# A recommendation tower on eight cores: twelve picked tables in place of ten, and grams of two samples

### What is the reference?

```python
e = jnp.stack([tbl_f[ids[:, f]] for f in range(26)], axis=1)          # 26 tables, rows of 128 fp32
combined = jnp.concatenate([dense[:, None, :], e], axis=1)            # (2048, 27, 128)
inter = jnp.einsum('bfd,bgd->bfg', combined, combined)                # a gram of each sample
iu, ju = jnp.triu_indices(27, k=1)
h = jnp.concatenate([dense, inter[:, iu, ju], dense], axis=1)         # (2048, 607)
h = jnp.maximum(h @ W_top1 + b_top1, 0.0)                             # 512
h = jnp.maximum(h @ W_top2 + b_top2, 0.0)                             # 256
y = h @ W_top3                                                        # 1
```

### What was edited?

Tables 3 and 7 (1250 rows, 10 parts) are picked too, so 12 are picked and 14 gathered; the rings hold 3 high parts and 7 raw tables, the seventh in the memory of the turned grams. Table 4 in order becomes the third uncut one. The last low part is made in two halves. Gram units 0 to 5 take two samples a matmul (16 matmuls), units 6 and 7 one (32 matmuls), each unit in one bank, four banks in turn; each of the last two is copied by one engine. ScalarE packs half of each tile. The dense rows' layer is computed for all 256 samples at once, half of it ahead of the grams and half around the first z; layer 1 and layer 2 are split by blocks among other work. Warm-up and spacer memsets are fewer.

```diff
-PICKED = [1, 4, 5, 8, 10, 14, 15, 17, 19, 20]
+PICKED = [1, 4, 5, 8, 10, 14, 15, 17, 19, 20, 3, 7]
-UNCUT = [0, 8]
+UNCUT = [0, 4, 8]
-HIGH_RING, LOW_RING, RAW_RING = 4, 3, 8
+HIGH_RING, LOW_RING, RAW_RING = 3, 3, 7
-GROUP_CUTS = [0, 3, 6, 8]
+GROUP_CUTS = [0, 3, 6, 7]
+ALONE_FROM = 6
-WARM_UP = [5, 9]
+WARM_UP = [5, 2]
-SPACED_FROM = 1
+SPACED_FROM = 3
...
             def gram(n):
-                if n >= 2:
-                    for taken in gram_taken.values():
-                        pe.wait_ge(taken, n - 1)
+                if n >= GRAM_RING:
+                    wait_gram_taken(n - GRAM_RING)
                 for q in range(UNIT_QUADS):
-                    at = (n * UNIT_QUADS + q) * QUAD
-                    four = xt[:, at:at + QUAD, :]
-                    last = nc.tensor.matmul(p_gram[:, n % 2, q, 0:QUAD * COLS],
-                                            four.rearrange("p s f -> p (s f)"), four[:, :, 1:1 + COLS],
-                                            start=True, stop=True)
+                    at = q * POSITIONS if n >= ALONE_FROM else q * 2 * POSITIONS
+                    count = 1 if n >= ALONE_FROM else 2
+                    for s in range(0, QUAD, count):
+                        first = (n * UNIT_QUADS + q) * QUAD + s
+                        some = xt[:, first:first + count, :]
+                        last = nc.tensor.matmul(p_unit[32 * s:32 * (s + count), n % GRAM_RING, at:at + count * COLS],
+                                                some.rearrange("p s f -> p (s f)"), some[:, :, 1:1 + COLS],
+                                                start=True, stop=True)
                 last.then_inc(gram_ready, 1)
...
-            def layer1_dense(c):
...
-                for m in range(L1_BLOCKS):
-
-                    nc.tensor.matmul(p_out[:, m // 2, (m % 2) * P:(m % 2 + 1) * P], wd[:, m * P:(m + 1) * P],
-                                     dense_t[:, c * P:(c + 1) * P], start=(m % 2 == 0), stop=False,
-                                     skip_group_check=True)
+            def layer1_dense(m):
...
+                nc.tensor.matmul(p_out[:, m // 2, m % 2 * ROWS_PER_CORE:(m % 2 + 1) * ROWS_PER_CORE],
+                                 wd[:, m * P:(m + 1) * P], dense_t[:], start=(m % 2 == 0), stop=False,
+                                 skip_group_check=True)
...
             pick(9)
             transpose(1, 1)
+            pick(10)
+            transpose(1, 2)
+            pick(11)
+            layer1_dense(0)
+            layer1_dense(1)
+            transpose(2, 0)
...
             gram(0)
             gram(1)
-            transpose(1, 2)
+            transpose(2, 1)
+            transpose(2, 2)
             wait_share_taken(1)
             gram(2)
             gram(3)
-            transpose(2, 0)
-            transpose(2, 1)
-            transpose(2, 2)
-            layer1_dense(0)
             wait_share_taken(2)
             gram(4)
             gram(5)
+            layer1_dense(2)
             transpose_z(0, 0)
             transpose_z(0, 1)
-            layer1(0)
+            layer1_dense(3)
+            layer1(0, 0)
             transpose(3, 0)
             transpose(3, 1)
+            layer1(0, 1)
             transpose(3, 2)
+            layer1(0, 2)
             wait_share_taken(3)
             gram(6)
             gram(7)
 
-            layer1_dense(1)
-            layer2(0)
+            layer1(0, 3)
+            layer2(0, 0)
+            layer2(0, 1)
             transpose_z(1, 0)
             transpose_z(1, 1)
+            layer2(0, 2)
+            layer2(0, 3)
+            layer1(1, 0)
+            layer1(1, 1)
             layer3(0)
-            layer1(1)
-            layer2(1)
+            layer1(1, 2)
+            layer1(1, 3)
+            for m in range(L1_BLOCKS):
+                layer2(1, m)
             layer3(1)
```

More of the change, by code:

```diff
@@ L25 @@
 PAIRS = N // 2
-PICK_ROWS = ROWS[PICKED[0]]
-PARTS = -(-PICK_ROWS // P)
-assert N % 2 == 0 and all(ROWS[f] == PICK_ROWS for f in PICKED)
-UNCUT = [0, 8]
+PARTS_OF = [-(-ROWS[f] // P) for f in PICKED]
+PARTS, SMALL_PARTS = max(PARTS_OF), min(PARTS_OF)
+assert N % 2 == 0 and all(PARTS_OF[u] == PARTS_OF[u + 1] for u in range(0, N, 2))
+assert set(PARTS_OF) == {PARTS, SMALL_PARTS}
+UNCUT = [0, 4, 8]
 CUT = [u for u in range(N) if u not in UNCUT]
 HOT_RING = 2
-HIGH_RING, LOW_RING, RAW_RING = 4, 3, 8
+HIGH_RING, LOW_RING, RAW_RING = 3, 3, 7
 POSITIONS = 32
@@ L132, in build @@
         grams = sb("grams", [P, TILES, COLS, QUADS], fp32)
-        turned = sb("turned", [P, TILES, COLS, POSITIONS], fp32)
+        last_place = sb("last_place", [P, TILES * COLS * POSITIONS], fp32)
+        turned = last_place[:].rearrange("p (c f r) -> p c f r", c=TILES, f=COLS)
+        tab_raw = ([raw_places[:, n, :, :] for n in range(RAW_RING - 1)]
+                   + [last_place[:, 0:PARTS * DIM].rearrange("p (k d) -> p k d", k=PARTS)])
         packed = sb("packed", [P, TILES, len(CHUNKS), P], fp32)
@@ L137, in build @@
         wd_raw = sb("wd_raw", [P, 2, HIDDEN1], fp32)
-        wd = sb("wd", [P, HIDDEN1], fp32)
         w2s = sb("w2s", [P, L1_BLOCKS, HIDDEN2], fp32)
         small = sb("small", [P, CONSTS], fp32)
+        small_rows = sb("small_rows", [P, SMALL_PARTS], fp32)
+        less = sb("less", [P, 1], fp32)
         spacer = sb("spacer", [P, -(-SPACERS // QUARTERS), SPACER], fp16)
@@ L159, in build @@
         IN_GRAMS = 4
+        p_unit = p_gram[:].rearrange("p c (b q) s -> p (c b) (q s)", b=2)
+        GRAM_RING = 4
         p_l2 = [[p_gram[:, 0, 4 * b + c, :] for b in range(L2_BLOCKS)] for c in range(TILES)]
         p_y = [p_gram[0:1, 0, TILES + c, :] for c in range(TILES)]
+        p_l1 = [[p_out[:, m // 2, (m % 2 * TILES + c) * P:(m % 2 * TILES + c + 1) * P] for m in range(L1_BLOCKS)]
+                for c in range(TILES)]
         gather_ids_loaded, ids_loaded = sem("gather_ids_loaded"), sem("ids_loaded")
@@ L177, in build @@
         gram_taken = {"act": sem("gram_taken_act"), "dve": sem("gram_taken_dve")}
-        turned_ready, packed_ready = sem("turned_ready"), sem("packed_ready")
+        turned_ready, packed_ready = [[sem(f"{of}{half}") for half in range(HALVES)]
+                                      for of in ("turned_ready", "packed_ready")]
         wd_added = sem("wd_added")
         l1_ready, l2_ready, l3_ready = sem("l1_ready"), sem("l2_ready"), sem("l3_ready")
-        h1_taken = {"act": sem("h1_taken_act"), "dve": sem("h1_taken_dve")}
+        h1_taken = [[sem(f"h1_taken{c}_{bank}") for bank in range(2)] for c in range(TILES)]
         h2_taken = [[sem(f"h2_taken{c}_{b}") for b in range(L2_BLOCKS)] for c in range(TILES)]
         y_ready, y_stored = sem("y_ready"), sem("y_stored")
-        TRANSPOSES = [("ids", 0, "act"), ("top", 0, "act"), ("dense", 0, "act"),
+        TRANSPOSES = [("ids", 4, "act"), ("ids", 5, "act"), ("top", 0, "act"), ("dense", 0, "act"),
                       (0, 0, "act"), (0, 1, "act"), (0, 2, "act"), (1, 0, "act"), (1, 1, "act"), (1, 2, "act"),
@@ L197, in taken_count, with takes_gram, gram_count @@
             return sum(by == taken_by(t) for _, _, by in TRANSPOSES[:t + 1])
+        def takes_gram(by, n):
+            return n < ALONE_FROM or by == ("dve" if n % 2 else "act")
+        def gram_count(by, n):
+            return sum(takes_gram(by, m) for m in range(n + 1))
         block = ctx.enter_context(nc.Block())
@@ L208, in _ @@
                     sp.wait_ge(picked_out, u - RAW_RING + 1)
-                sp.dma_start(tab_raw[:, u % RAW_RING, :, :], picked[u]).then_inc(tab_loaded[u], 16)
+                parts = PARTS_OF[u]
+                sp.dma_start(tab_raw[u % RAW_RING][:, 0:parts, :],
+                             picked[u].rearrange("p k d -> (p k) d")[0:P * parts, :]
+                             .rearrange("(p k) d -> p k d", k=parts)).then_inc(tab_loaded[u], 16)
+                if u == WD_BEHIND:
+                    sp.dma_start(wd_raw[:], w_dense).then_inc(wd_loaded, 16)
             for k, first, stop in TRI_LOADS:
@@ L263, in pick @@
                 to = p_out[:, i % 2, at:at + ROWS_PER_CORE]
-                for k in range(PARTS):
+                parts = PARTS_OF[u]
+                for k in range(parts):
                     hot = onehot[:, i % HOT_RING, u % 2, k, :]
                     if u in UNCUT:
-                        last = first = nc.tensor.matmul(to, tab_raw[:, u % RAW_RING, k, :], hot.bitcast(fp32),
-                                                        start=(k == 0), stop=(k == PARTS - 1))
+                        last = first = nc.tensor.matmul(to, tab_raw[u % RAW_RING][:, k, :], hot.bitcast(fp32),
+                                                        start=(k == 0), stop=(k == parts - 1))
                     else:
@@ L271, in pick @@
                         first = nc.tensor.matmul(to, tab_high[:, n % HIGH_RING, k, :], hot, start=(k == 0), stop=False)
```

(122 more changed lines are left out.)

95 lines of the change are left out of this document (55 added, 40 removed).

### What did one profiled run look like?

The page is one execution under the profiler, slowest core; times in us unless marked ns, Lnnn a source line. Parts: engine busy times, 40 slices in busy tenths (PEclk is TensorE's granted clock), DMA queues, the critical chain, the costliest instruction groups (busy, mean ns, idle before and its releaser), DMA issues.

```text
span 84.8 us, 1397 instructions; the slowest of 8 cores (81.9 to 84.8 us)
## 1 busy us (share of the span) xinstructions
PE 70.1 (83%) x496; PEld 64.6 (76%) x496; DVE 42.7 (50%) x91; ACT 29.6 (35%) x60; POOL 51.5 (61%) x69
## 2 busy tenths in 40 slices
PE   3859999992916997999979399599697599999891
PEld 3747998991906996998969299499596499979770
DVE  3319999106999989995003305924505021850210
ACT  0639261087091099051043504503422220352011
POOL 3087898879999999998899889888900000000000
PEclk9999999999999579999999999999999956999999
DMA  0599999999967983321111121012110000000000
GB/s 1 65 301 313 302 272 332 313 294 299 346 184 140 292 258 112 117 85 52 37 60 31 31 58 35 31 39 62 31 31 0 0 0 0 0 0 8 0 0 0
DMA packets 3816, 9.61 MB, mean 113 GB/s; under 512 B 930, under 2 KB 1328, under 8 KB 3809
## 3 DMA queue, kind: packets, MB, share of 16 engines
q1 hardware_dynamic: 2365, 7.21, 26.6%
q0 software_dynamic: 1024, 2.10, 10.3%
q10 hardware_dynamic: 420, 0.21, 1.0%
HBM read 9.52 MB, written 0.00 MB: 112 GB/s over the span
## 4 chain that ended last, share of the span: by engine, by line
PE 68%; DVE 10%; ACT 10%; issue 5%; DMA 4%; SPq 0%; DVEq 0%; ACTq 0%
PE p_gram L320 20%; PE p_out L358 9%; PE p_out L267 8%; PE p_out L271 7%; PE p_out L272 6%; DVE onehot L595 5%; PE p_out L388 4%; PE p_gram L376 4%; DMA ids_raw<-picked_ids 4%; ACT tab_high L492 3%; PE p_out L345 2%; PE p_gram L246 2%; PE p_tr L301 2%; ACT xt L496 2%; ACT grams L461 2%
## 5 line engine op out<-in xcount | busy, mean ns | idle before, releaser
L237 POOL DMA_INDIRECT rows<-tbl,idx x32 | 37.3, 1166 | 8.3 <-issue 5.7
L271 PE MATMUL p_out<-onehot,tab_high 128*128 128x256 f32 x64 | 17.5, 308 | 4.6 <-DVE tab_low L602 4.2
L320 PE MATMUL p_gram<-xt 128*128 128x104 f32 x128 | 16.8, 294 | 2.8 <-ACT xt L453 2.2
L595 DVE TENSOR_SCALAR onehot<-ids_all,small 128x512 fp32r<-128x512 f16 x40 | 18.3, 531 | 1.5 <-ACT ids_all L480 1.5
L320 PEld LDWEIGHTS p_gram<-xt 128*128 128x128 f32 x128 | 16.2, 209 | 3.5 <-issue 3.4
L271 PEld LDWEIGHTS p_out<-onehot,tab_high 128*128 128x128 f32 x64 | 13.1, 204 | 5.3 <-issue 5.2
L272 PE MATMUL p_out<-onehot,tab_low 128*128 128x256 f32 x64 | 16.7, 295 | 0.0
L461 DVE COPY grams<-p_gram 32x208 f32<-32x208 f32 x16 | 6.0, 377 | 19.6 <-PE p_gram L320 19.5
L236 POOL MEMSET spacer<- 32x512 f16 x24 | 13.5, 562 | 1.0
L272 PEld LDWEIGHTS p_out<-onehot,tab_low 128*128 128x128 f32 x64 | 13.2, 206 | 0.0
L602 DVE TENSOR_TENSOR tab_low<-tab_raw,tab_high 128x1024 fp32r<-128x1024 f32 x8 | 9.5, 1218 | 4.9 <-ACT tab_high L492 4.9
(11 more groups left out here) (46 smaller groups left out, 46.3 us busy)
## 6 DMA issues: line engine op xcount, KB each, us to landing
tab_raw<-picked SPq DMA_DIRECT2D x10, 512.0 KB, 10.4
rows<-tbl,idx POOLq DMA_INDIRECT x32, 5.5
wd_raw<-w_dense SPq DMA_DIRECT2D x1, 512.0 KB, 15.2
w2s<-w SPq DMA_DIRECT2D x1, 512.0 KB, 14.3
w_tri_s<-w_pairs SPq DMA_DIRECT2D x1, 208.0 KB
w_tri_s<-w_pairs SPq DMA_DIRECT2D x1, 176.0 KB
w_tri_s<-w_pairs SPq DMA_DIRECT2D x1, 140.0 KB
w_tri_s<-w_pairs SPq DMA_DIRECT2D x1, 136.0 KB
```

What stands on the lines that cost most here:

```text
L237: pool.indirect_dma_start(rows[:, share, n, :], None, tables[n], bass.IndirectOffsetOnAxis(idx[:, share, n:n + 1], 0)).then_inc(gathered[s ...
L271: first = nc.tensor.matmul(to, tab_high[:, n % HIGH_RING, k, :], hot, start=(k == 0), stop=False)
L320: last = nc.tensor.matmul(p_gram[:, n % 2, q, 0:QUAD * COLS], four.rearrange("p s f -> p (s f)"), four[:, :, 1:1 + COLS], start=True, stop ...
L595: nc.vector.tensor_scalar(onehot[:, i % HOT_RING, :, k, :], ids_all[:, 2 * i:2 * i + 2, :], small[:, C_ROWS + k:C_ROWS + k + 1], None, ALU ...
```

### How long did it take before?

| | |
|---|---|
| time, median of 3 runs | 85.84 us (85.42 to 86.23) |
| the profiled execution: its own time | 86.49 us |
| span of its slowest core | 84.8 us |
| TensorE matmul busy | 70.1 us (83%) |
| VectorE, ScalarE, GpSimd busy | 42.7, 29.6, 51.5 us |

### What happened to the run time?

Run time went down by 7.2%.

| | before | after |
|---|---|---|
| time, median of 3 runs | 85.84 us | 79.55 us (79.18 to 80.14) |
| ratio of the runs, 95% interval | | 0.928 [0.916, 0.939] |
| the profiled execution: its own time | 86.49 us | 79.18 us |
| span of its slowest core | 84.8 us | 76.4 us |
| spans of the second die's four cores (profiled execution) | 81.9 to 84.8 us | 71.2 to 74.5 us |

A forecast was written before the change was run, and what follows sets the result against it. VectorE's supply was taken to bound the picks, TensorE the path behind the first gram. Written sum: 85.84 + 5.2 - 2.6 - 2.5 - 1.0 + 1.4 - 0.7 = 84.6 us, tipped to 84.3, range 81.5 to 87.2.

The forecast's parts named there:

- The first gram starts 5 to 5.5 us later: Pick stage ahead of the grams: added picks and moved work, less savings, put the first gram near 48.7 us, from 43.45.
- some 3 us: Ahead of the first gram: seven fewer warm-up matmuls and shorter waits would give back about 3 us.
- The bound behind that step: Pick stage: VectorE supplies one-hots and low parts to TensorE; the change adds 6.4 us of work on VectorE.
- the 1.5 us counted for a third uncut table: Picks on TensorE: making one more table uncut adds 1.5 us, within 6.3 us of added TensorE work.
- A gram unit costs the same, 1.9 us: Grams on TensorE: half the weight columns and twice the matmuls leave a unit's cost at 1.9 us.
- Single samples perhaps 0.7 us more a unit: Last two gram units, one sample a matmul: perhaps 0.7 us more each, 1.4 us in the sum.
- The gathers did not end the path: Behind the first gram: gathers end much earlier but did not end the path, which is TensorE's; no size given.
- The clock gives back 1 us: Pair of grams that took 5.42 us against another's 3.80: may regain 1.6 us if the clock holds; 1 us counted.
- The way to the other side: Gram units: a floor per instruction makes each cost 2.4 us or more, 4 us over eight, time 88 us; slower 0.25.

### Why was the prediction wrong in size?

The kernel took 79.55 us where 84.3 (81.5 to 87.2) was predicted: the direction was right, the gain four times the one forecast. That the direction was right is in part luck. The terms of the sum add to 85.6 us and not to the 84.6 that stands there, a gain of 0.2 us, and the right sign came from two errors in the same direction, in the part ahead of the first gram and in the part behind it.

The main cause of the 6.3 us is that the grams became cheaper, and that the gathers ended early enough to let this show. With two samples a matmul, neighbouring matmuls write different output partitions and overlap: two units take 2.08 us in place of 3.80. The four pairs of units fell from 16.8 us to 7.5 us on a core that nothing disturbed. With only the grams put back to four samples, the kernel took 82.8 us, 3.2 us more, and 5.4 us more on the second die. The new grams alone, put into the kernel before, brought only 1.7 us (3.5 on the second die), since TensorE then waited up to 5.7 us for gathered rows.

The second die, cores 4 to 7, was hardly disturbed in any run, and its typical span gives the steps: 83.0 us before, 79.5 with the new grams, 75.7 with 16 of the 24 spacer memsets between the gathers taken out as well, and 72.1 for the whole change. On the first die the early gathers paid only together with the twelve picked tables. With ten tables the kernel took 90 to 92 us, slower than before, as TensorE of one core stood still for up to 12.3 us in its grams, against 2.2 us on the slowest core of the kernel after. Why that is so stays open. Two moved queue entries carried a further 1.6 us.

- **"The first gram starts 5 to 5.5 us later"** failed: 0.7 us later. The added work was right, 6.3 us of picks on TensorE and about 2 us of other work. What was mis-sized is the "some 3 us" given back by warm-ups and shorter waits: it was 7.6. Between the end of the first two picks and the first gram TensorE had stood idle for 5.1 us before (26.1 us, 21.0 of them busy), 4.2 of it between 17 and 27 us, and had then run some picks at half clock; after, it stood idle for 0.1 of 26.2 us. The warm-ups gave back nothing: the seven fewer saved 2.4 us at their own place, but the top rows behind them took 1.79 us in place of 0.99 and the first pick 5.43 in place of 3.46. No run changed the warm-ups alone.
- **The bound behind that step** failed too. I had read VectorE as the bound, adding 6.4 us of its work to its last one-hot, although it had sat idle for 4.65 us itself, waiting for a high part that ScalarE's queue held back. With the third high part and the top rows put back to their old places a wait of 1.5 us returned on TensorE and the kernel lost 1.6 us. TensorE's other wait before, 2.6 us for the fifth table's low part, has gone with that low part: the 1.5 us counted for a third uncut table bought it off. This is read from the traces and was not tried apart.
- **"A gram unit costs the same, 1.9 us"** failed, and was the largest step. The reasoning up to it was right: a record's price goes with its stationary columns, and with all matmuls put in one column group, that is, writing the same output partitions, two units cost 3.91 us, as against 3.80 before. What was left out is that the two matmuls of a quad write different output partitions and so overlap: 2.08 us. The Trainium skill, TensorEngine Tiling (Array Packing), Key Properties, says that different tiles of the array operate independently and can load weights and multiply in parallel. This case's trace agrees, 2.08 us against 3.91.
- **"Single samples perhaps 0.7 us more a unit"** had the wrong sign: two such units take 1.45 us, less than half of 3.80. In one column group they take 4.21 us, 0.2 us more a unit.
- **"The gathers did not end the path"** was true of the kernel before and no longer true once the grams are cheaper. With only the new grams, the chain that ended last ran through GpSimd to the last gather's landing at 64.0 us. I used it as if slack did not shrink.
- **"The clock gives back 1 us"** held for the last pair of units and not for the stage. The last pair had taken 5.42 us; with four-sample grams in the new kernel it took 3.80 at full clock, so the clock gave back the full 1.6 us there, and with the new grams it took 1.45. The slowest core had 2.2 us of issue gaps in the earlier grams, and behind the first of them the granted clock was 0.67 and 0.65 from 50 to 60 us. There six units took from 44.15 to 56.00 us; on an undisturbed core they were over at 50.6.
- **The way to the other side**, a floor per instruction that makes a unit cost 2.4 us, did not come: 128 records of one sample take 1.46 us, 0.011 us each.

Sum on the slowest core: the part up to the first gram was forecast 5.2 us longer and was 0.7; the part behind it was forecast 5.4 us shorter and was 9.1 (41.3 to 32.3).

### What carries over to other kernels?

When a matmul computes more than is kept, split it so that its pieces land in different output partitions and alternate. Here the split alone was worth nothing (3.91 us for two units against 3.80) and the alternation halved it (2.08), so a look at whether neighbours share output partitions belongs in the sum. Before adding work to a stage's busiest engine, subtract that engine's own idle time in the stage and ask what held it. When one path gets much shorter, price the next one (here the gathers' last landing at 64 us) as a bound on the result. Add the terms of a sum twice: a slip of 1 us here was most of the forecast gain.

### What did the runs show of the hardware?

- The price of an fp32 record (two to a matmul here): 0.119 us with 128 stationary and 104 moving columns; 0.061 us with 64 and 52 in one column group; 0.033 us each when neighbours alternate between two groups; 0.033 us with 32 and 26 in one group, and 0.011 us when they go round four groups. A group is the set of output partitions written. Halving both sorts of columns halved the record, which does not tell them apart. The top rows' transposes do: with 128 stationary columns, one row and one moving column a record took 0.124 us. The Trainium skill, TensorE: Matmul & The Clock Gate, LDWEIGHTS (loading the stationary operand), puts the weight load's time on its columns alone, not on its rows; these transposes agree.
- The two dies are not alike in the waits named issue. In the profiled executions of the ten-table kernels with the new grams, TensorE of cores 0 to 3 lost up to 12.3 us to them within the grams, that of cores 4 to 7 nothing. In some runs VectorE and ScalarE stood too, up to 11.0 us in one wait. The granted clock fell as well: 0.50 in a stretch from 50 to 55 us in which TensorE was busy for 2.0 us, the lower of its two levels (1.2 and 2.4 GHz). What makes these engines stand was not shown.
